# Norms of a two-feed-forward layer with a long convolution: other buffers, other order of stores, loads and casts

### What is the reference?

```python
x = x + 0.5 * ffn(layernorm(x))      # x: 8 x 8192 x 1024
x = x + conv(layernorm(x), t)        # long convolution by rfft, t: 4096 x 1024
x = x + 0.5 * ffn(layernorm(x))

def ffn(x):                          # int32 weights times 1/127, hidden 3072
    return (silu(x @ wg.T) * (x @ wu.T)) @ wd.T
```

### What was edited?

The second norm of a block goes to tiles of its own (`lnout`, which share their places with `part`) instead of over `xb`, so its wait for the store of x1 is gone; the sums 0 and 2 of a later block wait for the stores of `lnout` instead. The dump of the gate and up weights goes a chunk a block, in blocks 2 to 9. In block 0 the last weight cast is issued ahead of the raw pieces, the load of block 1 after piece 3, the pieces' sums stand at other hidden tiles (`PIECE_AT`), and block 0's norm has its own tile (`ln0`). The norm of the next block is applied at hidden tiles 20 to 23 (19 to 22 before). At the end of `f1` the norms are made tile by tile and the last four are sent from SBUF to SBUF into `win`, with the constants of the convolution loaded ahead of them. At the end of the convolution the first block of `f3` is loaded ahead but for the last channel group, which the adds write straight into it; its norm stands between the last group's adds 7 and 8, and the weights are reloaded in another order.

```diff
+PIECE_AT = {3: ((0, 0),), 4: ((0, 1),), 6: ((1, 0),), 7: ((1, 1),), 9: ((2, 0),), 10: ((2, 1),),
+            12: ((3, 0),), 13: ((3, 1),), 18: ((4, 0),), 19: ((4, 1),), 22: ((5, 0),), 23: ((5, 1),)}
...
+WIN_PARTS = ((0, 0, 0, P), (1, 0, 64, 64), (1, 64, 0, 64))
...
-        self.part = [self.at(f"part{i}", 512, F32, 191488 + 2048 * i) for i in range(6)]
+        self.part = [self.at(f"part{i}", 512, F32, 199680 + 2048 * i) for i in range(6)]
+        self.lnout = [self.at(f"lnout{i}", DIM, BF16, 199680 + 2048 * k) for i, k in enumerate((4, 5, 0, 1))]
         self.raw = [self.at(f"raw{i}", 5 * DIM, BF16, 191488 + 10240 * i) for i in range(2)]
-        self.ln = self.at("ln", 4 * DIM, BF16, 203776)
+        self.ln = self.at("ln", 4 * DIM, BF16, 191488)
+        self.ln0 = self.at("ln0", 4 * DIM, BF16, 103424)
...
-            if grp < 2 * WCH - 1:
-                self.cast_weight(g, "gu"[grp % 2], grp // 2)
+            if grp == NGRP - 1:
+                g.wait_ge(s["tr"], 64)
+            self.cast_weight(g, "gu"[grp % 2], grp // 2)
         g.wait_ge(self.th_out, 16 * NGRP)
         for n in range(NPIECE):
-            if n == 1:
-                g.wait_ge(s["tr"], 64)
...
-            if n == 1:
-                self.cast_weight(g, "u", WCH - 1)
+            if n == 3:
                 self.load_x(g, 1)
         for i in range(2, NBLK):
             for pr in (0, 1):
-                g.wait_ge(s[f"ln2_out{pr}"], 32 * (i - 1))
+                g.wait_ge(s[f"x1_out{pr}"], 32 * (i - 1))
+                g.wait_ge(s["l2"], 4 * (i - 2) + 2 * pr + 2)
                 self.load_x_pair(g, i, pr)
...
-            if f1 and i == 1:
-                n = NHT * DIM // WCH
-                for k in "gu":
-                    for q in range(WCH):
-                        sy.wait_ge(self.w_in[k][q], 16)
-                        sy.dma_start(out=self.s_w[k][:, q * n:(q + 1) * n], in_=self.w[k][:, q * n:(q + 1) * n]
-                                     ).then_inc(self.w_dump, 16)
...
-            if f1:
+            if f1 and last:
+                self.store_ln2(sy, b, 0)
+                self.conv_const(sy)
+                self.store_ln2(sy, b, 1)
                 self.store_x1(sy, b, 1)
-                if not last:
-                    self.store_ln2(sy, b, 1)
+            elif f1:
+                self.store_x1(sy, b, 1)
+                self.store_ln2(sy, b, 1)
...
+            elif f1 and 2 <= i < 2 + 2 * WCH:
+                k, q, n = "gu"[i % 2], (i - 2) // 2, NHT * DIM // WCH
+                sy.wait_ge(self.w_in[k][q], 16)
+                sy.dma_start(out=self.s_w[k][:, q * n:(q + 1) * n], in_=self.w[k][:, q * n:(q + 1) * n]
+                             ).then_inc(self.w_dump, 16)
...
     def store_ln2(self, sy, i, pr):
...
+            ln = self.ln[:, k * DIM:(k + 1) * DIM] if i == NBLK - 1 else self.lnout[k][:, :]
+            if i == NBLK - 1:
+                for h, to, frm, rows in WIN_PARTS:
+                    sy.dma_start(out=self.win[to:to + rows, 64 * (64 * h + m):64 * (64 * h + m + 1)],
+                                 in_=ln[frm:frm + rows, 64 * h:64 * h + 64]).then_inc(s["last"], 16)
...
+    def conv_const(self, sy):
+        s = self.fs["f1"]
+        sy.wait_ge(s["ev"], self.posts(NBLK - 1, 5, 1))
+        sy.dma_start(out=self.wi[:, :], in_=self.c_in["c_w"][:, :]).then_inc(self.c_hw, 16)
+        sy.dma_start(out=self.yh[:, 3 * NS * P:], in_=self.c_in["c_h"][:, :]).then_inc(self.c_hw, 16)
         for n in range(3):
             self.load_that(sy, n)
...
+        sy.wait_ge(self.c_s2, S2E * NGRP)
+        for q in (0, 1):
+            for k in "gu":
+                self.reload(sy, k, q)
+        sy.wait_ge(self.c_i1, I1E * NGRP)
+        sy.wait_ge(self.x2_out[0], 16 * (NGRP - 1))
+        last = (NGRP - 1) * P
+        for pr in (0, 1):
+            sy.dma_start(out=self.block_x("f3", 0)[:, 2 * DIM * pr:2 * DIM * (pr + 1)].rearrange(
+                "p (j d) -> p j d", j=2)[:, :, 0:last],
+                in_=self.s_x2[2 * pr:2 * pr + 2, :, 0:last].rearrange("j p d -> p j d")
+                ).then_inc(self.fs["f3"][f"x_in0{pr}"], 16)
+        sy.wait_ge(self.c_mul, NCK * NGRP)
+        for q in (2, 3):
+            for k in "gu":
+                self.reload(sy, k, q)
...
-    def down_vector(self, v, tag, i, m):
+    def down_vector(self, v, tag, i, m, tiles=(0, 1)):
...
+            if f1 and i and m in (0, 2):
+                pr = 1 if m == 0 else 0
+                v.wait_ge(s[f"ln2_out{pr}"], 32 * i)
...
     def norm2_apply(self, v, i, pr):
-        s = self.fs["f1"]
-        v.wait_ge(s[f"x1_out{pr}"], 32 * (i + 1))
         for k in (2 * pr, 2 * pr + 1):
-            self.apply(v, self.xb[i % 2][:, k * DIM:(k + 1) * DIM], self.xb[i % 2], 1, k).then_inc(s["l2"], 1)
+            self.apply(v, self.lnout[k][:, :], self.xb[i % 2], 1, k).then_inc(self.fs["f1"]["l2"], 1)
...
+            if f1 and i == 1:
+                for b in (0, 1):
+                    v.wait_ge(self.wm_out[b], 16 * NM * NPIECE // 2)
...
-                if f1 and i == 0 and 2 <= ht < 2 + 3 * NPIECE and ht % 3 != 1:
-                    self.weight_sums(v, (ht - 2) // 3, (ht - 2) % 3)
+                if f1 and i == 0 and ht in PIECE_AT:
+                    for n, which in PIECE_AT[ht]:
+                        self.weight_sums(v, n, which)
...
-                    if f1 and i == 0 and ht == 19:
-                        for b in (0, 1):
-                            v.wait_ge(self.wm_out[b], 16 * NM * NPIECE // 2)
-                    if 19 <= ht <= 22:
-                        k = ht - 19
+                    if 20 <= ht <= 23:
+                        k = ht - 20
+                        if f1 and i == 0 and k == 0:
+                            v.wait_ge(self.wm_out[0], 16 * NM * NPIECE // 2)
                         self.apply(v, self.ln[:, k * DIM:(k + 1) * DIM], xn, 0, k).then_inc(s["ln"], 1)
...
-            self.down_vector(v, tag, i, m)
-            if f1 and m >= 5:
-                self.norm2_stats(v, st, i, m - 5)
-                self.rsqrt(v, st, 1, 2 * (m - 5), 2 * (m - 5) + 2)
-                for k in (2 * (m - 5), 2 * (m - 5) + 1):
+            for tt in (0, 1):
+                self.down_vector(v, tag, i, m, (tt,))
+                if f1 and m >= 5:
+                    k = 2 * (m - 5) + tt
+                    v.wait_ge(s["ev"], self.posts(i, m, tt))
+                    self.tile_stats(v, st, self.xb[i % 2], 1, k)
+                    self.rsqrt(v, st, 1, k, k + 1)
                     self.apply(v, self.ln[:, k * DIM:(k + 1) * DIM], self.xb[i % 2], 1, k).then_inc(s["l2"], 1)
...
+            if grp == NGRP - 1 and e == 0:
+                to = self.block_x("f3", 0).rearrange("p (j d) -> p j d", j=4)[:, :, grp * P:]
+                v.tensor_add(to, xs.rearrange("p (j c) -> p j c", j=4),
+                             self.pb[4].rearrange("p (j c) -> p j c", j=4)).then_inc(self.c_x2, 1)
+                continue
             v.tensor_add(xs, xs, self.pb[4 + e % 4][:, :]).then_inc(self.c_x2, 1)
+            if grp == NGRP - 1 and e == 7:
+                v.wait_ge(self.c_x2, I2E * grp + 1)
+                self.first_norm(v, "f3", st)
```

More of the change, by code:

```diff
@@ L108, in place @@
         self.wm = [self.at(f"wm{i}", HK * 512, BF16, 158720 + 12288 * i) for i in range(2)]
-        self.wx = [self.at(f"wx{i}", HK * 512, BF16, off) for i, off in enumerate((17408, 29696, 66560))]
+        self.wx = [self.at(f"wx{i}", HK * 512, BF16, off) for i, off in enumerate((66560, 78848, 41984))]
         self.xb = [self.at("xb0", 4 * DIM, BF16, 211968), self.at("xb1", 4 * DIM, BF16, 183296)]
-        self.part = [self.at(f"part{i}", 512, F32, 191488 + 2048 * i) for i in range(6)]
+        self.part = [self.at(f"part{i}", 512, F32, 199680 + 2048 * i) for i in range(6)]
+        self.lnout = [self.at(f"lnout{i}", DIM, BF16, 199680 + 2048 * k) for i, k in enumerate((4, 5, 0, 1))]
         self.raw = [self.at(f"raw{i}", 5 * DIM, BF16, 191488 + 10240 * i) for i in range(2)]
-        self.ln = self.at("ln", 4 * DIM, BF16, 203776)
+        self.ln = self.at("ln", 4 * DIM, BF16, 191488)
+        self.ln0 = self.at("ln0", 4 * DIM, BF16, 103424)
         self.xnT = self.at("xnT", NCH * 512, BF16, 220160)
+        self.part3 = [self.at(f"qart{i}", 512, F32, 207872 + 2048 * i) for i in range(6)]
+        self.xb3 = self.at("xb3", 4 * DIM, BF16, 220160)
+        self.xnT3 = self.at("xnT3", NCH * 512, BF16, 199680)
         self.bst = [self.at("bst0", 4 * 12, F32, 228352), self.at("bst1", 4 * 12, F32, 228544)]
@@ L119, in place @@
         self.tmp = [self.at("tmp0", 4, F32, 229120), self.at("tmp1", 4, F32, 229184)]
[L121 to L125, removed]
+        self.tg = self.at("tg_sb", NS * 2 * P, BF16, 115712)
+        self.tf = self.at("tf_sb", NR, BF16, 140288)
+        self.twin = self.at("twin", 64 * 64, BF16, 140480)
+        self.tB = self.at("tB", P * 3 * NS, BF16, 148672)
+        self.tX = self.at("tX", P * 2 * NS, BF16, 185536)
```

(91 more changed lines are left out.)

### What does the profiler show before the change?

One profiled execution on the slowest core, in us unless ns is written; L12 is line 12 of the kernel. 1 busy time (PEld: TensorE's weight loads), 2 busy tenths in 40 slices (PEclk: granted clock), 3 DMA queues, 4 the chain that ended last, 5 costly groups with the idle time before them and its releaser, 6 DMA issues.

```text
span 4738.9 us, 71142 instructions; the slowest of 8 cores (4706.5 to 4738.9 us)
## 1 busy us (share of the span) xinstructions
PE 4397.3 (93%) x27136; PEld 2212.1 (47%) x27136; DVE 2382.3 (50%) x4766; ACT 833.5 (18%) x1185; POOL 79.0 (2%) x98
## 2 busy tenths in 40 slices
PE   5777999999999999999688859999999999999999
PEld 4633444444444444444377744444444444444444
DVE  5644555555555555554377744444444444444443
ACT  3410111111111111111166621111111111111110
POOL 0000000000000000000000000000000000000000
PEclk8788999999999999999799879999999999999999
DMA  8787444444444444445556562333344333433343
GB/s 186 211 183 223 119 128 114 116 130 127 116 119 121 119 114 125 129 129 160 163 168 175 168 220 82 128 129 129 129 129 129 128 127 127 124 128 128 129 129 138
DMA packets 432443, 660.60 MB, mean 139 GB/s; under 512 B 343792, under 2 KB 350320, under 8 KB 395376
## 3 DMA queue, kind: packets, MB, share of 16 engines
q1 hardware_dynamic: 413712, 578.46, 39.9%
q0 software_dynamic: 18400, 77.60, 8.2%
HBM read 533.84 MB, written 132.64 MB: 141 GB/s over the span
## 4 chain that ended last, share of the span: by engine, by line
PE 79%; DMA 9%; DVE 7%; issue 2%; SPq 2%; ACT 1%; DVEq 0%; ACTq 0%; POOLq 0%
PE pair L581 25%; PE pair L574 24%; PE pair L605 23%; DMA s_x<-xb 4%; DMA wm<-s_wm 2%; PE pair L543 1%; PE pair L544 1%; PE pair L685 1%; PE pair L626 1%; DVE T L939 1%; PE pair L530 1%; SPq L266 1%; DMA raw<-wd 1%; DMA s_wm<-raw 1%; PE pair L649 1%
## 5 line engine op out<-in xcount | busy, mean ns | idle before, releaser
L581 PE MATMUL pair<-xnT,wu_sb 128*128 128x512 bf16 x6144 | 1471.4, 383 | 79.7 <-DVE hid L878 79.7
L574 PE MATMUL pair<-xnT,wg_sb 128*128 128x512 bf16 x6144 | 1462.2, 381 | 40.3 <-DMA xnT<-ln 35.6
L605 PE MATMUL pair<-wm,hid 128*128 128x512 bf16 x5232 | 1161.8, 380 | 29.2 <-DMA wm<-s_wm 29.0
L995 ACT ACTIVATE hid<-pair 128x512 bf16<-128x512 f32 x768 | 458.7, 597 | 3475.8 <-PE pair L574 3465.1
L878 DVE TENSOR_TENSOR hid<-hid,pair 128x512 bf16<-128x512 bf16 x768 | 525.0, 687 | 1045.3 <-PE pair L581 1015.9
L581 PEld LDWEIGHTS pair<-xnT,wu_sb 128*128 128x128 bf16 x6144 | 603.9, 98 | 821.1 <-issue 109.8
L574 PEld LDWEIGHTS pair<-xnT,wg_sb 128*128 128x128 bf16 x6144 | 604.1, 98 | 776.9 <-issue 61.3
L605 PEld LDWEIGHTS pair<-wm,hid 128*128 128x128 bf16 x5232 | 511.6, 98 | 651.5 <-issue 39.3
L820 DVE SCALAR_TENSOR_TENSOR part<-pair,part 128x512 f32<-128x512 f32 x384 | 256.4, 688 | 516.0 <-PE pair L605 516.0
L820 DVE SCALAR_TENSOR_TENSOR part<-pair,xb 128x512 f32<-128x512 f32 x256 | 169.4, 683 | 65.8 <-PE pair L605 65.8
L800 DVE TENSOR_TENSOR hid<-hid 128x512 bf16<-128x512 bf16 x384 | 163.3, 425 | 41.0 <-DVE hid L878 1.4
(11 more groups left out here) (57 smaller groups left out, 2140.0 us busy)
## 6 DMA issues: line engine op xcount, KB each, us to landing
wm<-s_wm SPq DMA_DIRECT2D x216, 1536.0 KB, 7.5
out<-part SPq DMA_DIRECT2D x128, 256.0 KB, 8.3
s_that<-tX SPq DMA_DIRECT2D x8, 3072.0 KB, 12.2
T<-s_that SPq DMA_DIRECT2D x32, 768.0 KB, 4.4
xb<-xw POOLq DMA_DIRECT2D x32, 512.0 KB, 8.6
s_x<-xb SPq DMA_DIRECT2D x64, 256.0 KB, 9.0
x<-s_x POOLq DMA_DIRECT2D x8, 2048.0 KB, 9.0
s_x<-x POOLq DMA_DIRECT2D x32, 512.0 KB, 6.1
```

Source lines behind the costliest of these rows:

```text
L574: ins = t.matmul(pg[q][:, :], wg[:, ht, c, :], xt[:, c, :], start=(c == 0), stop=(c == NCH - 1))
L581: ins = t.matmul(pu[q][:, :], wu[:, ht, c, :], xt[:, c, :], start=(c == 0), stop=(c == NCH - 1))
L605: ins = t.matmul(self.m_bank(i, m, tt), hid[:, M_HID[m], k, tt * P:(tt + 1) * P], wm[:, k, :], start=(k == 0), stop=(k == HK - 1))
L995: sc.activation(hid[:, a:a + 2, ht % HK, :], self.pb[ht % 2].rearrange("p (a s) -> p a s", a=2), AF.Silu, scale=SCALE).then_inc(s["silu"], 1)
```

### How long did it take before?

| what | value |
|---|---|
| time, median of 3 runs | 4741.45 us (4738.57 to 4747.93) |
| the profiled execution, its own time | 4740.51 us |
| its span on the slowest core | 4738.9 us (cores 4706.5 to 4738.9) |
| granted TensorE clock, cores | 0.957 to 0.962 |
| busy: PE / DVE / ACT / POOL | 4397.3 / 2382.3 / 833.5 / 79.0 us |
| moved by DMA | 660.60 MB |
| chain of waits, by engine | PE 79%, DMA 9%, DVE 7% |

### What was predicted before the run?

The prediction took TensorE to bound the kernel almost everywhere, so only its waits could be won: 100 + 12 + 13 + 20 = 145 us, from 4741 to 4596 us, range 4555 to 4645 us.

### What happened to the run time?

New time over old: 0.974, so faster.

| | before | after |
|---|---|---|
| time, median (of four executions before, three after) | 4741.7 us | 4620.2 us |
| ratio, 95% interval | | 0.974 (0.972 to 0.976) |
| span, slowest core | 4738.9 us (core 0) | 4618.6 us (core 1) |
| spans of all cores | 4706.5 to 4738.9 us | 4601.1 to 4618.6 us |

The kernel is 121.5 us faster. An execution of all eight cores is now and then slowed by a lower granted clock on one die; such executions are left out of every time here, and a stretch is read only where its clock was not lowered.

A forecast was written before the change was run, and what follows sets the result against it.

The forecast's parts named there:

- 106 us of excess, of which 100 will go: First feed-forward, blocks 1 to 15: writing the norm elsewhere and dumping a chunk a block gain 100 of 106 us.
- the way to end slower: VectorE's norm work alone starves TensorE each block, queued dumps and reloads delay weight loads; near 4755 us, chance of slower 0.03.
- The transposes of a block: Later transposes, one step nearer the block's end, should hide under the two products that follow; no size given.
- Block 0 gains 12 us: First block: weight sums wait 20.1 us for raw pieces; starting the pieces earlier gains 12 us.
- The convolution's entry gains 13 us: Convolution's entry, 28.2 us of waiting: a direct copy saves the trip through memory and gains 13 us.
- Both objections: Convolution's entry: separate norms add VectorE work and constants queue ahead of the last copy; no separate sizes, gain counted 13 us.
- The second feed-forward's entry gains 20 us: Second feed-forward's entry, one wait of 35.1 us: dropping the trip through memory gains 20 us, despite norm and queued transposes.

### Why was the prediction right, and where it was not?

The main cause of the 121.5 us is the end of one wait. Before, the second norm was written over its block, so VectorE had to let the store of that block leave; TensorE ran dry once a block, and after most of these stalls its next matmuls ran at half clock. Put back by one line into the changed kernel, this wait alone cost 83.5 us (4703.7 against 4620.2 us), and blocks 2 to 15 of the first feed-forward took 124.4 us each again, against 119.2 us without it and 124.2 us before. The second cause is the weight dump: put back into block 1 in one piece, it cost 30 us (4649.9 us).

- *In blocks 1 to 15 of the first feed-forward the average block is longer than one of the second feed-forward; that makes 106 us of excess, of which 100 will go.* Right: 97 us went, and blocks 2 to 15 now last 119.2 us, against 119.14 us in the second stage. The comparison with a stage that does the same matmuls without the wait sized the gain, in which the half-clock matmuls after each stall were included without being counted.
- *VectorE is only half busy, so its norm work will not starve TensorE by itself (the way to end slower).* Right: without the store's wait, TensorE waited for VectorE's hidden tiles in no block but the first.
- *The transposes of a block, now one step nearer its end, hide under the two products that follow.* Right: they cost TensorE under 1 us beyond the 20.5 us at the entry of the second feed-forward.
- *Block 0 gains 12 us, since the raw weight pieces start earlier.* 13 us. The old wait of 20.1 us is gone, but a new one of 7.1 us, for the last weight sum, stands ahead of the first down product. The split among the reordered loads and sums was not tried.
- *The convolution's entry gains 13 us, since the last norms go there directly and not through memory.* This step failed: 1 us. Both objections, the added VectorE work and the constants ahead of the last copy, were named and both taken too small. Before, 14.5 us passed from the last norm to the convolution's first matmul; the direct copy made it 8.5 us, and 3.2 us with the constants moved behind it, so 5.2 us were lost to the queue. The norms one tile at a time ended 56 us after the tail's first product (the first down product of the last block), and 50 us in pairs, as before; that took back the other 6 us. With the constants moved and the norms in pairs that stretch was 56.3 us and not 64.6, since the copies of two tiles then go out together and cost 3 us of the 6; that the whole kernel gains by it is not shown.
- *The second feed-forward's entry gains 20 us, since its first block no longer goes through memory.* The term was too large: 5.5 us. The mechanism was named (transposes behind reloads of the weights) but not sized: with half the reloads moved behind the transposes another 12.6 us came off that stretch and the kernel took 4606 to 4608 us. Besides, TensorE waits 11.1 us for an add behind the norm that now stands between the adds; what that norm costs in all was not tried.

The terms gave 145 us, the stretches 116, and of the 29 us between them 27 are the two entries. The range held because it reached 49 us beyond the forecast. The median core gained those 116 us (4726.5 to 4610.3 us); the time is that of the slowest core, core 0 before and core 1 after, and fell by 5 us more.

### What carries over to other kernels?

Where two stages run the same matmuls, the difference of their block times is a first price for what one of them waits for, the clock after each stall included; here it gave 106 us, of which 97 went. An update in place that must wait for the store of the old value puts a transfer on the path; another buffer takes it off. A shorter path for the last transfer is worth less while bulk loads stand ahead of it on its queue (here 5.2 of 11 us), and work that is split finer to feed it can cost as much as it saves: issue what is needed first, and let what is needed later follow.

### What was not expected of the hardware?

The issue itself was held while its queue had loads ahead. Behind 6.3 MB of reloads (four chunks of 1536 KB, issued 13 us earlier on the same queue), two of the four transposes took 5.01 and 12.15 us to issue on core 1 of the changed kernel:

```profile
2678.78 5.01 SPq L284
...
2683.90 12.15 SPq L284
...
2696.14 2.82 SPq L284
2699.05 4.48 DMA xnT<-ln
```

With these reloads issued behind them an issue on the chain took 1.2 us. So a transfer of a few microseconds inherited the backlog, and so did what the queue issued next: the loads behind the transposes went out at 2701.91 us, and at 2693.48 us with the reloads moved. The Trainium skill, DMA: Bandwidth & Descriptors, section on queues, rings and completion order, says that on each DMA engine the descriptors of one issuing engine's row (the pieces of its transfers, in one ring on each DMA engine) are consumed in ring order; the traces agree: a weight load, 7.4 us in the median, took 41.47 us when the weight dump was issued in one piece ahead of it.
